# Gathering three B tiles first, and moving the loads of B and of the weights against each other, in a gated feed-forward kernel

### What is the reference?

```python
gate = x @ W_gate.T + 0.5 * (x @ A_gate[i].T) @ B_gate[i].T    # i = lora_indices[b], W 2752 x 1024
up   = x @ W_up.T   + 0.5 * (x @ A_up[i].T) @ B_up[i].T
act  = silu(gate) * up
x    = x + act @ W_down.T + 0.5 * (act @ A_down[i].T) @ B_down[i].T
delta = lora_B @ lora_A * 0.5
n     = (weight + delta) / scale           # scale = exp(scale_log), one per 128 columns
q     = cb[searchsorted((cb[:-1] + cb[1:]) * 0.5, n)]
x     = x + x @ (((q - n) + n) * scale + delta).T
```

### Which lines change?

In the opening only tiles 1 to 3 of the first group's B are gathered first; unit 5, B tile 1 and unit 6 are loaded before the rest is gathered. In the loop over the units each B tile is loaded ahead of the unit before the one that it used to stand ahead of. ScalarE rounds B before Silu and VectorE splits B before the product; ScalarE's rounding of unit 5 goes behind the placing of t; the splits of the first delta move up.

```diff
             for b in range(BG):
-                if b == BG // 2:
-                    load_unit(5, 0, w_in[5 - U_P, :, :])
-                gather_b(0, b // 4, b % 4, first[b])
+                gather_b(0, b // 4, b % 4, first[b], slice(1, EARLY), b_early_gathered)
+            load_unit(5, 0, w_in[5 - U_P, :, :])
...
+            wait(b_early_gathered, 16 * BG)
+            load_b(1, b_source(0, 1), 2 * P)
+            load_unit(6, 0, w_in[6 - U_P, :, :])
+            for b in range(BG):
+                gather_b(0, b // 4, b % 4, first[b], slice(EARLY, FT))
...
-                    if 7 <= c <= 5 + 2 * NT and c % 2 == 1:
-                        q = (c - 5) // 2
+                    if 40 <= c <= 4 + 2 * NT and c % 2 == 0:
+                        q = (c - 4) // 2
                         load_b(g * LN_B + q, b_source(g, q), 2 * P)
...
-                wait(b_gathered, (g + 1) * (16 * BG))
                 with loop(sp, 2) as i:
                     for k in range(16):
...
                         if k % 2 == 1:
-                            q = i * 8 + (k + 1) // 2
+                            q = i * 8 + (k + 3) // 2
+                            if k == 1:
+                                wait(b_gathered, (g + 1) * (16 * BG))
                             load_b(g * LN_B + q, ...
-                        load_unit(6 + k, half + i * 8, ...
+                        load_unit(7 + k, half + i * 8, ...
...
                     load_b((g + 1) * LN_B, b_source(g + 1, 0), 2 * P)
                     unit(U_FFN + 4)
                     unit(U_FFN + 5)
+                    load_b((g + 1) * LN_B + 1, b_source(g + 1, 1), 2 * P)
+                    unit(U_FFN + 6)
...
# ScalarE
-            for c in range(U_A, SLOTS):
-                round_unit(c, 0)
+            round_unit(U_A, 0)
             round_ab(0, PIECES[0][1], q_b_first)
+            round_unit(U_A + 1, 0)
...
-                done(U_UP0)
-                round_unit(5, half)
                 done(U_A + 1)
                 place_t(2 * g, P, 2, gu_dst)
+                round_unit(5, half)
                 round_unit(6, half)
...
                             paired(q)
+                            round_b(g * LN_B + q + 1, 2 * P)
                             silu_pair(g * FT + q, 1 + k // 2)
-                            round_b(g * LN_B + q + 1, 2 * P)
...
# VectorE
             codebook(range(9, len(chain)))
+            split_ab(0, PIECES[0][1], q_b_first)
+            dve.wait_ge(exp_step, EXP_STEPS)
+            nc.vector.reciprocal(e_recip, e_scale).then_inc(scale_ready, 1)
             split_unit(U_A + 1, U_A + 1)
...
             split_unit(4, 4)
-            split_ab(0, PIECES[0][1], q_b_first)
             split_b(0, 2 * P)
...
                         split_unit(8 + at * 8 + k, base + i * 8 + (8 + k))
                         if k % 2 == 1:
                             q = i * 4 + (1 + k // 2)
+                            split_b(g * LN_B + q + 1, 2 * P)
                             product(g * FT + q, 1 + k // 2)
-                            split_b(g * LN_B + q + 1, 2 * P)
                             split_act(g * FT + q, 1 + k // 2, bass.ds(q, 1))
                         share(steps, k, 8)
```

More of the change, by code:

```diff
@@ L29 @@
 HALF_TG = TG // 2
+EARLY = 4
 UNIT = KT * P
@@ L158, in build @@
         x_loaded = [sem("x_loaded0"), sem("x_loaded1")]
-        b_first_loaded = sem("b_first_loaded")
+        b_first_loaded, b_early_gathered = sem("b_first_loaded"), sem("b_early_gathered")
         b_loaded, q_loaded, q_ab_loaded = sem("b_loaded"), sem("q_loaded"), sem("q_ab_loaded")
@@ L252, in gather_a, with gather_b @@
                              agu_in[one, :, :, :].rearrange("a p m n -> (a p) m n")).then_inc(a_gathered, 16)
-            def gather_b(g, s, b, one):
+            def gather_b(g, s, b, one, part=slice(0, FT), gathered=b_gathered):
                 rows, pair = slice(b % 2 * RANK, b % 2 * RANK + RANK), bass.ds(s * 2 + b // 2, 1)
-                sp.dma_start(bgu_g[bass.ds(g, 1), :, rows, pair, :].rearrange("a t k c n -> (a t) (k c) n"),
-                             bgu_in[one, :, :, :].rearrange("a t k n -> (a t) k n")).then_inc(b_gathered, 16)
+                sp.dma_start(bgu_g[bass.ds(g, 1), part, rows, pair, :].rearrange("a t k c n -> (a t) (k c) n"),
+                             bgu_in[one, part, :, :].rearrange("a t k n -> (a t) k n")).then_inc(gathered, 16)
             def gather_d(g, s, b, one):
@@ L352, in ffn @@
                         if k % 2 == 1:
-                            q = i * 8 + (k + 1) // 2
+                            q = i * 8 + (k + 3) // 2
+                            if k == 1:
+                                wait(b_gathered, (g + 1) * (16 * BG))
                             load_b(g * LN_B + q,
                                    bgu_g[bass.ds(g, 1), bass.ds(q, 1), :, :, :].rearrange("a t r c n -> (a t r) c n"), 2 * P)
-                        load_unit(6 + k, half + i * 8,
-                                  w_in[bass.ds(i * 16 + (6 + k - U_P), 1), :, :].rearrange("a p n -> (a p) n"))
+                        load_unit(7 + k, half + i * 8,
+                                  w_in[bass.ds(i * 16 + (7 + k - U_P), 1), :, :].rearrange("a p n -> (a p) n"))
                 wait(d_gathered, (g + 1) * (2 * 16 * BG))
-                for c in range(38, U_FFN):
+                for c in range(39, U_FFN):
                     unit(c)
@@ L797, in _ @@
             split_unit(4, 4)
-            split_ab(0, PIECES[0][1], q_b_first)
             split_b(0, 2 * P)
-            dve.wait_ge(exp_step, EXP_STEPS)
-            nc.vector.reciprocal(e_recip, e_scale).then_inc(scale_ready, 1)
             def piece_steps(n, width):
```

### What did one profiled run look like?

The page is one execution under the profiler, slowest core; times in us unless marked ns, Lnnn a source line. Parts: engine busy times, 40 slices in busy tenths (PEclk is TensorE's granted clock), DMA queues, the critical chain, the costliest instruction groups (busy, mean ns, idle before and its releaser), DMA issues.

```text
span 1789.9 us, 28558 instructions
## 1 busy us (share of the span) xinstructions
PE 1762.0 (98%) x8424; PEld 1479.6 (83%) x8424; DVE 1495.5 (84%) x2940; ACT 645.9 (36%) x811; POOL 156.0 (9%) x292
## 2 busy tenths in 40 slices
PE   7899999999999999999999999999999999999999
PEld 5688888888888888888888888888888888888887
DVE  5798987987899888987998888987999888896553
ACT  4433334224433334224433343224333343222221
POOL 5000000110000000010000001011000001000000
PEclk9899999999999999999999999999999999999999
DMA  7655544554655544554555545455554445445553
GB/s 213 194 170 179 170 136 130 171 173 131 189 181 172 159 143 145 166 166 147 185 172 170 162 130 168 154 167 144 159 155 142 144 130 176 151 144 192 187 188 101
DMA packets 161520, 288.87 MB, mean 161 GB/s; under 512 B 17938, under 2 KB 99490, under 8 KB 161074
## 3 DMA queue, kind: packets, MB, share of 16 engines
q1 hardware_dynamic: 149010, 256.96, 44.6%
q0 software_dynamic: 12448, 31.33, 7.3%
HBM read 266.91 MB, written 44.11 MB: 174 GB/s over the span
## 4 chain that ended last, share of the span: by engine, by line
PE 92%; DVE 3%; DMA 2%; issue 1%; SPq 1%; ACT 1%; ACTq 0%; DVEq 0%
PE out_ps L1056 12%; PE out_ps L1058 12%; PE out_ps L1057 12%; PE gate_ps L1056 8%; PE gate_ps L1058 8%; PE gate_ps L1057 8%; PE up_ps L1056 8%; PE up_ps L1058 8%; PE up_ps L1057 8%; PE t_ps L1169 2%; PE gate_ps L1086 2%; PE up_ps L1086 2%; PE out_ps L1086 1%; DVE w_lo L730 1%; DVE room L845 1%
## 5 line engine op out<-in xcount | busy, mean ns | idle before, releaser
L549 ACT ACTIVATE w_hi<-w_raw 128x1024 fp32r<-128x1024 f32 x320 | 350.0, 1094 | 837.1 <-PE up_ps L1058 255.2
L732 DVE TENSOR_TENSOR w_lo<-w_raw,w_hi 128x1024 fp32r<-128x1024 f32 x308 | 383.9, 1246 | 143.7 <-ACT w_hi L549 140.4
L845 DVE COPY_PREDICATED room<-q_mask,code_ps 128x256 f32<-128x256 uint8 (+1 forms) x840 | 363.2, 482 | 2.9
L1056 PE MATMUL gate_ps<-x_hi,w_hi 128*128 128x512 f32 (+1 forms) x712 | 282.7, 397 | 9.0 <-DVE x_lo L739 8.9
L1058 PE MATMUL gate_ps<-x_hi,w_lo 128*128 128x512 f32 (+1 forms) x712 | 279.3, 392 | 0.0
L1057 PE MATMUL gate_ps<-x_lo,w_hi 128*128 128x512 f32 (+1 forms) x712 | 279.0, 392 | 0.0
L839 DVE TENSOR_SCALAR q_mask<-room,thr 128x256 uint8<-128x256 f32 (+1 forms) x840 | 273.7, 367 | 0.7
L1056 PE MATMUL out_ps<-act_hi,w_hi 128*128 128x512 f32 x672 | 263.5, 392 | 0.0
L1056 PE MATMUL up_ps<-x_hi,w_hi 128*128 128x512 f32 x672 | 262.5, 391 | 0.2 <-DVE w_lo L732 0.2
L1058 PE MATMUL up_ps<-x_hi,w_lo 128*128 128x512 f32 x672 | 262.2, 390 | 0.0
L1057 PE MATMUL up_ps<-x_lo,w_hi 128*128 128x512 f32 x672 | 262.0, 390 | 0.0
(11 more groups left out here) (137 smaller groups left out, 2087.0 us busy)
## 6 DMA issues: line engine op xcount, KB each, us to landing
w_raw<-w_in SPq DMA_DIRECT2D x268, 512.0 KB, 3.7
b_raw<-bgu_gathered SPq DMA_DIRECT2D x261, 128.0 KB, 2.5
w_raw<-weff_scratch SPq DMA_DIRECT2D x32, 512.0 KB, 4.2
bgu_gathered<-bgu_in SPq DMA_DIRECT2D x32, 352.0 KB
x_scratch<-x POOLq DMA_DIRECT2D x32, 256.0 KB, 3.9
out<-x SPq DMA_DIRECT2D x31, 256.0 KB, 2.3
ad_gathered<-ad_in SPq DMA_DIRECT2D x32, 192.0 KB
w_raw<-ad_gathered SPq DMA_DIRECT2D x12, 512.0 KB, 3.4
```

The lines of the kernel that those rows point to most:

```text
L549: return nc.scalar.activation(dst, src, ACT.Copy)
L732: done = nc.vector.tensor_tensor(by_tile(w_lo, c % SLOTS), raw_by_tile(c, last), f32(by_tile(w_hi, c % SLOTS)), ALU.subtract)
L845: add(lambda: nc.vector.copy_predicated(target, q_mask[:, 2 * (i % 3) + chain, 0:width], code_of.to_broadcast([P, width])), after=0, befor ...
L1056: mm(out_ap, w_hi_ap, m_hi, start=start, stop=False)
```

### How long did it take before?

| what | before |
|---|---|
| time, median of 3 (lowest to highest) | 1794.77 us (1792.7 to 1795.53) |
| profiled execution: its own time, its span | 1791.54 us, 1789.9 us |
| TensorE busy | 1762.0 us, 98% of the span |
| VectorE busy | 1495.5 us, 84% |
| ScalarE busy | 645.9 us, 36% |
| mean granted TensorE clock | 0.996 |
| VectorE busy in 80 to 100 us, in 180 to 260 us | 18.78 of 20, 72.26 of 80 us |

### Did it help?

Change in run time: +11.5%.

The kernel became slower: 2001.51 us (median of 4, 1994.99 to 2002.89) against 1793.74 us (median of 4, 1791.73 to 1795.53) for the kernel before on the same chip, a ratio of 1.1149 with a 95% interval of [1.1136, 1.1163]. The profiled execution of after has a span of 1998.8 us, 208.9 us over that of before.

What follows compares the result with a forecast made beforehand. TensorE, busy 98% of the span, was taken as the bound. Loop excess of 96 to 144 us, less VectorE's lead and the opening's gain, with small group-start terms, summed to about +100 us: 1890 us, 8 in 10 between 1815 and 1935.

Steps and rivals of the forecast that it cites:

- The direction: Whole kernel: slower by over 0.2% with chance 0.83, within 0.2% with 0.07, faster by over 0.2% with 0.10.
- the mechanism: Loop loads: SyncE's wait for a B split now stands before the unit VectorE splits next, closing a loop of 13.0 us.
- The ring and its length: Loop, one B split's end to the next through issue, landing, rounding, quantizing steps and splits: 13.0 us a pair.
- The excess a pair: Loop: 1.2 to 1.8 us over TensorE's 11.8 us a pair; 80 pairs make 96 to 144 us.
- The 5 us a group that VectorE's lead was to absorb: First pairs of each of the four groups: VectorE's lead over TensorE absorbs some 5 us a group.
- The ends of the groups: Last pairs of each group: no term of their own, counted among the 80 pairs at 1.2 to 1.8 us.
- The opening: Kernel's opening: 2 to 5 us back from TensorE's 8.1 us wait for the second B tile.
- Group starts: Three group starts: later unit-5 splits cost about 2 us.
- Rounding B earlier: Rounding B earlier may give 1 us a group back.
- The clock: Rival named with the experiments: TensorE's granted clock, 0.996 before and 0.959 after, causes the slowdown; no chance given.

### Why the prediction failed in its size

The forecast was 1890 us, 1815 to 1935; measured were 2001.5 us. The direction and the mechanism held, and so did the cost of a pair in the middle of a group. The steps that failed are the last pairs of each group, which were counted like all others, the lead of VectorE, which was to absorb 20 us, and the opening. Of the 208.9 us by which the profiled span grew, 114 lie in the pairs in the middle of the groups, 71 in the last three pairs of each, 9 in the three later group starts, 5 in the opening and 10 elsewhere.

**The main cause** is the order of the loads in the loop over gate and up units. SyncE waits for the split of one B tile before it issues the next, and the change put this wait directly ahead of the weight unit that VectorE needs next, and the gathers ahead of the other unit. That ties split of B, issue, transfer, rounding and split of the unit into a ring of about 13.6 us a pair, where TensorE needs 11.9. With the order of the loads put back and all else kept, the kernel took 1813.2 us; with nothing but B's load moved one unit earlier in the kernel before, 1994.1 us (one run); with B's loads issued by ScalarE instead, 1818.6 us.

**The ring and its length: right to some 5%.** Forecast were 13.0 us from the end of a B split through issue, landing, rounding, steps and splits to the end of the next. The pair from 197 to 212 us of the changed kernel took 13.69 us. The excess of 0.7 us is nearly all in the quantizing steps, 3.34 us instead of 2.7; in this pair, as in every fourth, they hold the split of the next delta as well (0.29 and 0.42 us), which the sum left out.

**The excess a pair: right in the middle of a group.** Forecast were 1.2 to 1.8 us over a TensorE pair of 11.8 us. By the starts of TensorE's adapters' parts, the 17 pairs from the second tile of B to the nineteenth took 11.93 us on average before and 13.60 after: 1.67 us a pair, 114 us over 68 pairs.

**The 5 us a group that VectorE's lead was to absorb: not there.** At the start of a group there is no lead: even before the change the split of the second B tile ended only 0.05 to 0.26 us ahead of its use, and the lead then grew to 7.5 us within the group. In the ring it does not grow. In the second group of the changed kernel TensorE waited 1.76 us for B in the first pair already, and 1.52 in the next.

**The ends of the groups: mis-sized, the largest miss.** The last three pairs of each group were among the 80 at 1.2 to 1.8 us, 14 to 22 us for the twelve. They cost 70.9 us, 5.9 each. Most of it, 40 us, is in the very last pair. TensorE took 7.4 us for it before, since VectorE spent its lead of 7.5 us in these last three pairs (0.05 us were left at the last); with no lead TensorE waits out a whole turn of the ring, and the pair took 15.5 to 18.5 us. At the end of the first group another cause comes on top: B and two units went out at 292.56 to 294.88 us, just as GpSimd issued its six loads for the next piece (291.00 to 294.34), and the first unit landed after 7.69 us instead of 3.9. With the order of the loads put back the last three pairs took 126.0 us in all, against 124.0 before and 194.9 with the change; that the six loads caused the late landing is read from the timeline and was not tested by itself.

**The opening: wrong sign.** Forecast were 2 to 5 us back. It was seen that the second B tile still hangs on weight unit 7 and that unit 7 is issued behind gathers; it was not counted that splitting the gathers doubles their number. Eight gathers of 3 tiles took SyncE 7.45 us to issue, much like eight of the full 22 tiles before (7.38). SyncE then waited until 36.13 for the first set to land, and issued the second set for 9.40 us more ahead of unit 7. TensorE's wait for the second B tile went from 8.1 to 11.3 us, and the split of that tile came 4.7 us later.

**Group starts: somewhat low.** Forecast were about 2 us at each of three starts; the way from the first adapters' part to the second grew by 2.7 to 3.7 us there, 9.2 us in all. In the second group unit 5, now rounded behind the placing of t, freed its buffer later, and unit 7's load went out 6.7 us after the rounding of t began instead of 4.1.

**Rounding B earlier: no gain of its own.** Forecast was 1 us a group back. With the order of the loads put back and B still rounded and split ahead of Silu and the product, TensorE took 190.2 us for the pairs from the third B tile to the nineteenth of a group, as before. Only in the ring does it count: with Silu and the product ahead again, the changed kernel took 2041.7 us (one run), 40 us more.

**The clock: a consequence.** The mean granted clock fell from 0.996 to 0.959, and the first of the three gate matmuls went from 397 to 421 ns on average. But in most of the first group's loop, from 62 to 280 us, TensorE has at most 3% of the chain that ended last, and with the order of the loads put back the clock stood at 0.989. So there the lower clock fills time in which TensorE would otherwise have waited.

### What carries over to other kernels?

Before a load is moved in a queue that issues in order, list the wait ahead of each load and the consumer that needs the load behind it. If the wait's releaser is the engine that needs that load next, a ring has closed, and its length (wait to issue, landing, each engine's step, back to the releaser) must be set against the bottleneck's own time for each turn: here 11.9 us in the middle of a group, but 7.4 us in its last pair. Ask as well which lead the ring takes away, and where that lead was spent. A load with its own wait, issued from another engine where the wait is already met, held up none of its neighbours here.

### What did the runs show of the hardware?

The time that SyncE takes to issue a gather from device memory to device memory did not follow its size: in the opening 0.93 us each for 48 KB (3 tiles of 16 rows of 1 KB, eight in a row), 0.92 us for 352 KB before, 1.18 us for the 288 KB that were left.

TensorE's clock fell for some microseconds after some quite short waits. In the loop of after TensorE waited for the split of B for 1.94 us up to 184.42, for 0.16 us up to 198.26 and for 1.58 us up to 211.94. Stretches of 2 us of after (busy us and instructions of TensorE, its weight loads, VectorE, ScalarE and GpSimd, then the granted clock, the DMA share and GB/s):

```profile
184.00:186.00 2.00, 1.58 (x11) 1.43 (x12) 1.05 (x2) 0.63 (x1) 1.73 (x4) 0.93 0.40 116
186.00:188.00 2.00, 2.00 (x6) 1.63 (x5) 1.99 (x6) 0.00 (x0) 0.00 (x0) 0.50 0.93 248
188.00:190.00 2.00, 2.00 (x8) 1.55 (x8) 1.35 (x5) 0.00 (x0) 0.00 (x0) 0.71 0.91 289
190.00:192.00 2.00, 2.00 (x10) 1.68 (x9) 0.11 (x1) 1.06 (x1) 0.00 (x0) 1.00 0.72 203
...
214.00:216.00 2.00, 2.00 (x6) 1.54 (x6) 2.00 (x8) 0.00 (x0) 0.00 (x0) 0.50 0.82 248
...
218.00:220.00 2.00, 2.00 (x10) 1.67 (x9) 1.79 (x3) 0.18 (x1) 0.00 (x0) 1.00 0.85 260
```

After the waits of 1.94 and 1.58 us the granted clock went to 0.50, the 1.2 GHz level, for some 3 us, and six matmuls ran in 2 us instead of ten or eleven; after the one of 0.16 us it stayed at 2.4 GHz. The length of the wait does not decide it alone: after a wait of 1.56 us up to 128.31 the granted clock was 1.00 from 128 to 134 us. The pair that follows such a dip begins its wait for B later and waits less (0.16 us at 198.26), so here the dip took time that would otherwise have been idle.
